# Signs transposed in pairs: sums on VectorE, copies on ScalarE, and a second norm in two parts, in an eight-core attention and feed-forward kernel

**Profile.** One profiled execution on the slowest core, in us unless ns is written; L12 is line 12 of the kernel. 1 busy time (PEld: TensorE's weight loads), 2 busy tenths in 40 slices (PEclk: granted clock), 3 DMA queues, 4 the chain that ended last, 5 costly groups with the idle time before them and its releaser, 6 DMA issues.

```text
span 1914.6 us, 38141 instructions; the slowest of 8 cores (1900.8 to 1914.6 us)
## 1 busy us (share of the span) xinstructions
PE 1679.5 (88%) x15872; PEld 812.9 (42%) x15872; DVE 890.9 (47%) x1635; ACT 1324.1 (69%) x1402; POOL 121.1 (6%) x171
## 2 busy tenths in 40 slices
PE   4547789889988998989989999999999999996797
PEld 2334444444444444444444444444444444443343
DVE  7798846643564337333373331733234422124533
ACT  4667854367547865778768987789899899996120
POOL 1010001100110001000010000200001100001000
PEclk8568889999999998999999999999999999998898
DMA  9877662413341335213362142432143411233002
GB/s 266 220 223 231 181 81 57 129 51 87 80 128 45 104 67 133 74 47 105 68 163 59 57 111 68 128 90 65 57 119 96 124 48 52 65 74 80 22 3 42
DMA packets 117465, 186.70 MB, mean 98 GB/s; under 512 B 12592, under 2 KB 92464, under 8 KB 117296
## 3 DMA queue, kind: packets, MB, share of 16 engines
q1 hardware_dynamic: 103472, 133.93, 25.0%
q10 hardware_dynamic: 9216, 33.56, 6.0%
q0 software_dynamic: 4608, 16.78, 5.7%
HBM read 134.81 MB, written 49.42 MB: 96 GB/s over the span
## 4 chain that ended last, share of the span: by engine, by line
PE 64%; ACT 12%; DVE 12%; issue 8%; DMA 2%; POOL 0%; ACTq 0%; SPq 0%; DVEq 0%; POOLq 0%
PE ps_f L636 18%; PE ps_av L583 15%; PE ps_f L622 15%; PE ps_s L558 14%; ACT PT L681 5%; ACT g L696 4%; DVE stat L743 2%; ACT L681 1%; ACT L696 1%; DVE w1r L880 1%; DVE hst L849 1%; DMA w1raw<-w_in 1%; DVE y_win L771 1%; DVE w2r L897 1%; DVE xr L814 1%
## 5 line engine op out<-in xcount | busy, mean ns | idle before, releaser
L681 ACT ACTIVATE PT<-ps_s 128x1024 bf16<-128x1024 f32 (+3 forms) x1152 | 1034.2, 950 | 392.0 <-PE ps_s L558 360.6
L622 PE MATMUL ps_f<-xn2f,w1r 128*128 128x512 bf16 x2048 | 495.1, 386 | 5.8 <-DVE hst L849 2.7
L636 PE MATMUL ps_f<-w2r,g 128*128 128x512 fp8e4 x2048 | 491.1, 381 | 0.0
L583 PE MATMUL ps_av<-vt,PT 128*128 128x65 bf16 x8288 | 376.3, 196 | 77.4 <-DVE y_win L771 44.5
L849 DVE TENSOR_SCALAR hst<-ps_f,stat 128x512 f32<-128x512 f32 x256 | 207.0, 809 | 437.9 <-PE ps_f L622 372.9
L583 PEld LDWEIGHTS ps_av<-vt,PT 128*128 128x128 bf16 x8288 | 296.6, 98 | 255.4 <-issue 214.4
L558 PE MATMUL ps_s<-kq,kt 64*128 64x512 bf16 x1792 | 313.1, 392 | 27.0 <-ACT PT L681 24.0
L622 PEld LDWEIGHTS ps_f<-xn2f,w1r 128*128 128x128 fp8e4 x2048 | 186.1, 99 | 202.1 <-issue 14.0
L636 PEld LDWEIGHTS ps_f<-w2r,g 128*128 128x128 bf16 x2048 | 183.4, 98 | 178.8 <-issue 3.3
L558 PEld LDWEIGHTS ps_s<-kq,kt 64*128 64x128 bf16 x1792 | 75.3, 93 | 258.0 <-issue 135.4
L860 DVE TENSOR_TENSOR o<-ps_f,al2b 128x512 f32<-128x512 f32 x64 | 44.2, 691 | 294.2 <-PE ps_f L636 294.1
(11 more groups left out here) (54 smaller groups left out, 837.8 us busy)
## 6 DMA issues: line engine op xcount, KB each, us to landing
vt<-scr_v SPq DMA_DIRECT2D x280, 130.0 KB, 2.1
xr<-x_in SPq DMA_DIRECT2D x64, 512.0 KB, 5.5
kt<-scr_k SPq DMA_DIRECT2D x224, 128.0 KB, 2.6
w1raw<-w_in ACTq DMA_DIRECT2D x32, 512.0 KB, 6.1
out<-xr SPq DMA_DIRECT2D x32, 512.0 KB, 2.9
w2raw<-w_in ACTq DMA_DIRECT2D x32, 512.0 KB, 6.1
out<-o POOLq DMA_DIRECT2D x32, 512.0 KB, 5.6
scr_v<-xn SPq DMA_DIRECT2D x7, 1040.0 KB, 8.2
```

Source lines behind the costliest of these rows:

```text
L583: mm = pe.matmul(ps_av[:, h, 66 * qb:66 * qb + 65], PT[s % 3][:, h, P * qb:P * (qb + 1)], values[:, 65 * h:65 * h + 65], start=(kc == 0 an ...
L622: mm = pe.matmul(ps_f[b], w1r[:, hc, c, :], xn2f[w % 2][:, c, :], start=(c == 0), stop=(c == 7))
L636: mm = pe.matmul(ps_f[b], g[:, k, P * t:P * (t + 1)], w2r[:, k, 512 * dh:512 * (dh + 1)], start=(k == 0), stop=(k == 31))
L681: exp = act.activation(PT[s % 3][:, :, c0:512], ps_s[s % 2][:, :, c0:512], AF.Exp, bias=-SHIFT, scale=0.125).then_inc(s_exp, 1)
```

**Old kernel.**

| what | value |
|---|---|
| median time, 3 runs | 1913.72 us (1911.5 to 1913.94) |
| the profiled execution: time, and span of its slowest core | 1916.14 us, 1914.6 us |
| TensorE matmuls busy | 1679.5 us, 88% of the span |
| ScalarE busy | 1324.1 us, 69% |
| VectorE busy | 890.9 us, 47% |
| TensorE busy from 0 to 50, 50 to 100, 100 to 150, 150 to 200 us | 20.3, 29.2, 20.3, 36.9 us |
| moved by DMA in the same stretches | 264, 233, 215, 232 GB/s |

**Computes.**

```python
x = x + layernorm(attention(layernorm(x)))       # x: (8, 4096, 1024) fp32
x = x + layernorm(ffn(layernorm(x)))

# attention: q = k = v = the normed rows, 16 heads of 64, causal softmax(q k / 8) v
# ffn:  w1 (4096, 1024), w2 (1024, 4096), both binarized row by row:
bw = mean(abs(w), axis=1, keepdims=True) * sign(w)
h  = gelu(x @ bw1.T + b1)                        # exact gelu
out = h @ bw2.T + b2
```

**Change tried.** Signs are written by ScalarE as fp8 (one byte), and two neighbours are taken as one bf16 word, so that a tile needs 4 transposes in place of 8 and half a PSUM bank. The copy out of PSUM is 512 words, made by ScalarE (Identity), and the two signs of a word stay beside each other in `w1r` and `w2r`: the matmuls read every second byte. All 64 sums of absolute values are taken by VectorE, none by ScalarE. So that the pairs match, the second norm writes its columns in the order even, odd within 256, and the rows of w1 and b1 are dealt out in pairs. The second norm's event `x1` (residual sum, then mean and variance) becomes two, `x1` and `x1s`. In `plan()` second-norm tiles are tried first in their early stages, VectorE's events are placed up to 1.3 us ahead (0.5 before), and the costs follow the new work.

```diff
 plan(), try_tiles:
-        open_ = [i for i, t in enumerate(tiles) if stage_of[t] < 4][:4]
-        for i in open_:
+        open_ = [i for i, t in enumerate(tiles) if stage_of[t] < 5][:4]
+        for early, i in [(True, i) for i in open_ if tiles[i][0] == "st"] + [(False, i) for i in open_]:
...
+            if early and st > 1:
+                continue
...
-                if at > pe + 0.1 or dve > pe + 0.5 or (w >= 2 and spot(sc_at)):
+                if at > pe + 0.1 or dve > pe + 1.3 or (w >= 2 and spot(sc_at)):
...
                 order.append(("x1", w, n % 4))
-                ready[t] = power(vector(ready[t], 3.1) + 0.1)
+                ready[t] = vector(ready[t], 1.45) + 0.1
                 stage_of[t] = 2
                 return True
...
+                order.append(("x1s", w, n % 4))
+                ready[t] = power(vector(ready[t], 1.75) + 0.1)
+                stage_of[t] = 3
+                return True
 plan(), try_prep:
                 order.append(("w1b", i) if i < 32 else ("w2t", (i - 32) // 4, (i - 32) % 4))
-                pe += 0.55
+                pe += 0.3
                 uses[b] += 1
-                banks[b] = vector(pe + 0.2, 0.7) + 0.1
+                act = max(act, pe + 0.2) + 0.55
+                banks[b] = act + 0.1
...
-                    and (i % 2 or dve <= pe + 1.2)):
+                    and dve <= pe + 1.3):
...
-                act = max(act, pe) + (1.95 if i % 2 else 0.92)
+                act = max(act, pe) + 0.92
+                vector(pe, 1.21)
 build_program:
+    w1_rows = w1_in.rearrange("(c i) p d -> c (i p) d", i=2).rearrange("c (q e) d -> c e q d", e=2)
...
-    w1r = sb("w1r", [P, 32, 8, P], SIGN)
-    w2r = sb("w2r", [P, 32, D], SIGN)
+    w1r = sb("w1r", [P, 32, 4, P, 2], SIGN)
+    w2r = sb("w2r", [P, 16, D, 2], SIGN)
+    w1w = w1r.rearrange("p h c r e -> p h (c r e)").bitcast(BF16)
+    w2w = w2r.rearrange("p k d e -> p k (d e)").bitcast(BF16)
...
-    sw = [xn2f[1][:, 2 * i:2 * i + 2, :].rearrange("p a q -> p (a q)") for i in range(4)]
+    sw = [xn2f[1][:, i, :].bitcast(SIGN) for i in range(4)]
+    sww = [xn2f[1][:, i, :] for i in range(4)]
 TensorE, f1 and f2:
-                        mm = pe.matmul(ps_f[b], w1r[:, hc, c, :],
+                        mm = pe.matmul(ps_f[b], w1r[:, hc, c // 2, :, c % 2],
...
-                                       w2r[:, k, 512 * dh:512 * (dh + 1)],
+                                       w2r[:, k // 2, 512 * dh:512 * (dh + 1), k % 2],
 TensorE, w1b (w2t alike):
-                    for a in range(8):
+                    for a in range(4):
                         tr = pe.transpose(ps_fb[b][:, P * a:P * (a + 1)],
-                                          sw[hc % 4][:, P * a:P * (a + 1)], ident)
+                                          sww[hc % 4][:, P * a:P * (a + 1)], ident)
 ScalarE:
+                elif name == "w1b":
+                    hc = ev[1]
+                    b, u = USE[ev]
+                    act.activation(w1w[:, hc, :], ps_fb[b][:, 0:512], AF.Identity
+                                    )._wait_ge(s_full[b], u + 1).then_inc(s_free[b], 1)
+                elif name == "w2t":
+                    dc, i = ev[1:]
+                    b, u = USE[ev]
+                    act.activation(w2w[:, 4 * i:4 * i + 4, P * dc:P * (dc + 1)],
+                                    ps_fb[b][:, 0:512].rearrange("p (a q) -> p a q", q=P), AF.Identity
+                                    )._wait_ge(s_full[b], u + 1).then_inc(s_free[b], 1)
 ScalarE, w1a (w2a alike):
-                    if hc % 2:
-                        act.activation(sw[hc % 4], w1raw[hc % 4], AF.Abs,
-                                       accum_out=alpha1[:, hc:hc + 1]).then_inc(s_w1a, 1)
-                        act.wait_ge(s_w1a, hc // 2 + 1)
-                    act.activation(sw[hc % 4], w1raw[hc % 4], AF.Sign).then_inc(s_w1s, 1)
+                    act.activation(sw[hc % 4], w1raw[hc % 4], AF.Sign, saturate=False).then_inc(s_w1s, 1)
                     if 1 <= hc < 29:
                         act.wait_ge(s_w1s, hc)
-                        act.wait_ge(s_w1r, (hc + 1) // 2)
+                        act.wait_ge(s_w1r, hc)
                         load_w1raw(hc + 3)
 VectorE:
+                elif name == "x1s":
+                    w, t = ev[1:]
+                    n = 4 * w + t
                     dve.wait_ge(s_x1, n + 1)
-                    mean_and_variance(xr[i % NX], mv2[t], ve2[t], s_ve2)
+                    mean_and_variance(xr[TILE[("st", n)] % NX], mv2[t], ve2[t], s_ve2)
...
-                    dve.tensor_scalar(out=xn[:, :, t, 1:P + 1],
-                                      in0=xr[i % NX].rearrange("p (a c) -> p a c", c=P),
+                    dve.tensor_scalar(out=xn[:, :, t, 1:P + 1].rearrange("p (c e) q -> p c e q", e=2),
+                                      in0=xr[i % NX].rearrange("p (c q e) -> p c e q", q=P, e=2),
...
-                elif name == "w1b":
-                    hc = ev[1]
-                    b, u = USE[ev]
-                    dve.tensor_copy(w1r[:, hc, :, :].rearrange("p c q -> p (c q)"), ps_fb[b], saturate=False
-                                    )._wait_ge(s_full[b], u + 1).then_inc(s_free[b], 1)
-                elif name == "w1a" and ev[1] % 2 == 0:
+                elif name == "w1a":
...
-                elif name == "w2a" and ev[2] % 2 == 0:
+                elif name == "w2a":
...
-                    dve.tensor_copy(w2r[:, 8 * i:8 * i + 8, P * dc:P * (dc + 1)],
-                                    ps_fb[b].rearrange("p (a q) -> p a q", q=P), saturate=False
-                                    )._wait_ge(s_full[b], u + 1).then_inc(s_free[b], 1)
```

More of the change, by code:

```diff
@@ L124, in try_tiles @@
                 if tiles[i - 4] not in steps_done:
+                    if early:
+                        continue
                     break
                 loaded[t] = steps_done[tiles[i - 4]] + (12.0 if pe < 150 else 6.0)
+            if early and st > 1:
+                continue
             if kind == "ln1":
@@ L139, in try_tiles @@
                 ready[t] = power(vector(at, 1.75) + 0.1)
-                stage_of[t] = 1
+                stage_of[t] = 3 if kind == "ln1" else 1
                 return True
-            if st == 1 and kind == "st":
-                if loaded[t] > pe or dve > pe + 0.5 or (w >= 2 and spot(sc_at)):
+            if st == 1:
+                if loaded[t] > pe or dve > pe + 1.3 or (w >= 2 and spot(sc_at)):
                     continue
                 order.append(("x1", w, n % 4))
-                ready[t] = power(vector(ready[t], 3.1) + 0.1)
+                ready[t] = vector(ready[t], 1.45) + 0.1
                 stage_of[t] = 2
                 return True
-            if st in (1, 2):
-                if i >= 8 and (stage_of[tiles[i - 4]] < 4 or xn_free[i % 4] > pe) or dve > pe + 0.5:
+            if st == 2:
+                if dve > pe + 1.3 or (w >= 2 and spot(sc_at)):
+                    continue
+                order.append(("x1s", w, n % 4))
+                ready[t] = power(vector(ready[t], 1.75) + 0.1)
+                stage_of[t] = 3
+                return True
+            if st == 3:
+                if i >= 8 and (stage_of[tiles[i - 4]] < 5 or xn_free[i % 4] > pe) or dve > pe + 1.3:
                     continue
@@ L153, in try_tiles @@
                 ready[t] = vector(ready[t], 0.82) + 0.2
-                stage_of[t] = 3
+                stage_of[t] = 4
                 return True
             b = bank()
-            if banks[b] > pe or (i and stage_of[tiles[i - 1]] < 4):
+            if banks[b] > pe or (i and stage_of[tiles[i - 1]] < 5):
                 continue
@@ L166, in try_tiles @@
             banks[b] = vector(pe + 0.2, 0.7) + 0.1
-            stage_of[t] = 4
+            stage_of[t] = 5
             steps_done[t] = pe + 1.0
@@ L196, in try_prep @@
             if (turned >= i - 3 and LOAD_AT + LOAD * (i + 1) <= pe and act <= pe + GATE
-                    and (i % 2 or dve <= pe + 1.2)):
+                    and dve <= pe + 1.3):
                 order.append(("w1a", i) if i < 32 else ("w2a", (i - 32) // 4, i % 4))
-                act = max(act, pe) + (1.95 if i % 2 else 0.92)
+                act = max(act, pe) + 0.92
+                vector(pe, 1.21)
                 sign_done[i] = act + 0.1
-                if i % 2 == 0:
-                    sign_done[i] = max(sign_done[i], vector(pe, 1.21) + 0.1)
                 signed += 1
@@ L529, in build_program @@
     s_w2r = sem("s_w2r")
-    s_w1a = sem("s_w1a")
-    s_w2a = sem("s_w2a")
     s_al2 = sem("s_al2")
@@ L656, in pe_program @@
                     pe.wait_ge(s_w2s, 4 * dc + i + 1)
-                    for a in range(8):
+                    for a in range(4):
                         tr = pe.transpose(ps_fb[b][:, P * a:P * (a + 1)],
-                                          sw[i][:, P * a:P * (a + 1)], ident)
+                                          sww[i][:, P * a:P * (a + 1)], ident)
```

(20 more changed lines are left out.)

**Forecast.** It took VectorE to bound the weight preparation and TensorE the kernel after 250 us; of VectorE's net 38 us, 21 were counted as saved, ScalarE level and second norm nothing, giving 1893 us, between 1872 and 1912.

**After the run.** Run time went down by 0.9%.

The changed kernel takes 1896.19 us (median; 1896.05 to 1898.21), the kernel before beside it 1913.83 us: a ratio of 0.991 (95% interval 0.990 to 0.993), 17.6 us less. Time and range were forecast well. The trace shows another way to them than the one forecast.

The account below looks back on a forecast made before the run.

Parts of the forecast that it names:

- The preparation gets shorter, and that comes off the end: Weight preparation: 21 us saved, nearly all coming off the end, because a fixed queue of matmuls follows it.
- VectorE decides there, and ScalarE stands level: Weight preparation: VectorE bounds it and loses some 38 us net; ScalarE swaps 33.7 us of Abs for 35 of copies.
- the 38 us that VectorE was relieved of: VectorE, first 245 us: loses 77.3 us of casts, gains 38.8 us of sums; a bit over half taken as saved.
- estimate 0.55: ScalarE's 64 copies of 512 elements: half a pass of 1,024, about 0.55 us each, 35 us in all.
- The second norm in two parts: I count nothing: Second norm: splitting it lets short VectorE work in between; nothing was counted for it.
- the forecast of -21: Whole kernel: 21 us saved, a bit over half of VectorE's net 38 us in the weight preparation.
- The strongest way to the other side: Feed-forward's 4,096 matmuls reading signs with a gap: at 10 ns each 41 us lost, about 1934 us; slower 0.10.

**Why the prediction was right in its time and wrong in its reason.**

**The main cause.** The kernel became 17.6 us faster because VectorE's work on the second norm, behind each window's attention, holds up the next window less. The attention output of a window stands in one buffer, `y_win`; the next window's first write into it stands in VectorE's order behind the four residual sums that read it, and TensorE waits for that write. Now the second norm's tiles are tried first, the residual sums stand apart from their statistics, and VectorE's events are placed up to 1.3 us ahead (the lead; 0.5 before). Between 300 and 1000 us this wait fell from 29.1 to 8.3 us, and in that stretch TensorE gained 22.6 us of work on the kernel before (from 1.3 behind to 21.3 ahead). With only these three edits put into the kernel before, the wait is 8.3 us too, the gain there 19.2 us, and the kernel takes 1897.6 to 1901.7 us. No part does it alone: the first two edits without the lead leave a wait of 19.0 us and gain 8.6 us there, the lead alone 22.8 and 7.4, the new preparation of the weights alone 29.9 and -4.2. In all eight variants, what TensorE gains from 300 to 1000 us lies within 4 us of what this wait loses. Outside that stretch this does not hold. In the whole change the wait grew from 11.5 to 20.1 us before 300 us, and behind 1000 us some 7 us are lost again, where all of TensorE's waits together grew from 55.6 to 62.7 us.

**"The preparation gets shorter, and that comes off the end."** This is the step that failed. The prediction expected 21 us from a shorter preparation. In the changed kernel it became longer: the last copy of w2, with which the preparation ends, came at 287 us (median of the cores) in place of 245. At 250 us TensorE was in fact some 17 us ahead, but it lost all of that by 300 us, where it waited for w2 and had done 1.3 us less work than in the kernel before; by 1000 us it was 21 us ahead. The gain that lasted arose behind the preparation, where the prediction had looked for none.

**"VectorE decides there, and ScalarE stands level."** Right as a mechanism; the size is open. With the weights' part alone VectorE was busy 175.8 us of the first 260 in place of 206.7, and ScalarE 175.6 in place of 174.7. The last copy came at 234 us, TensorE was 11.7 us ahead at 300 us, and the spans were 8.7 us shorter than in the trace of the kernel before (1896.7 against 1905.4), but 19.5 us shorter than those of the kernel before on the same chip. So the 38 us that VectorE was relieved of brought 0.23 to 0.51 us for each; the prediction had taken 0.55. When 64 sums as long as the casts were put back on VectorE and all else was left as it was, the last copy went to 264 us and the spans to 1926.3 us: 77 us of VectorE's time cost 29.6 us by the traces and 33.9 by the spans on the same chips, 0.38 to 0.44 us for each. ScalarE's copies took 0.60 and 0.62 us (estimate 0.55).

**"The second norm in two parts: I count nothing."** This term was put at zero, and most of the gain came by it: with the norm's two edits alone (tiles tried first, sums apart from statistics) the kernel took 1892.5 us, a ratio of 0.989 (0.986 to 0.991), as much as the whole change; the spans were 16.0 us under the trace of the kernel before. More than half of that, 10.7 us, was there at 300 us already, and which wait brought it is not shown: the wait for `y_win` fell only from 11.5 to 9.1 us by then. The profile of before had a row for the wait, which the prediction left unread. It is the idle time before the value products, 44.5 us of it put down to the writing of `y_win` over the whole run:

```profile
L583 PE MATMUL ps_av<-vt,PT 128*128 128x65 bf16 x8288 | 376.3, 196 | 77.4 <-DVE y_win L771 44.5
```

A wait behind a queue of work, some of which need not stand there, is what an order of events can change.

**The lead, on which the prediction said nothing.** It has two signs. On the kernel before, the lead alone gains: ratio 0.993 (0.991 to 0.996). In the whole change it loses: without it the kernel takes 1880.2 us, a ratio of 0.982 (0.980 to 0.984), against 1897.7 us and 0.991 with it on the same chip, 17.5 us. It does shorten the wait for `y_win` from 300 to 1000 us here too, from 15.1 to 8.3 us, but costs more before. In `plan()` the norm's tiles are tried ahead of the weights, and with the lead they are let into VectorE's queue turn after turn. For some 32 us, about 219 to 250 us, no tile of w2 is finished, and for as long around 92 to 125 us no tile of w1; TensorE runs out of allowed work between 250 and 300 us, where it is busy 37.5 to 44.2 us at a granted clock of 0.77 to 0.86, against 48.3 to 48.7 us at full clock without the lead. At 250 us both were some 17 us ahead of the kernel before; at 300 us the one without the lead was 17.8 ahead and the one with it 1.3 behind. That the late preparation is the lead's only way to cost time is not shown: when `plan()` was made to count the preparation at its old costs, the last copy came 26 us sooner, at 261 us, and the time was the same, 1896.4 us, with TensorE just as far behind at 300 us.

**The sum.** By the traces the spans of the parts are: the weights alone -8.7, the norm's two edits alone -16.0, both together -31.8, the lead on top +17.4, which makes -14.4 (1905.4 to 1891.0; the time, which goes by the slowest core, moved by 17.6). By the kernel before on the same chip they are -19.5, -20.8, -32.0 and +14.9, which makes -17.1. By either, the forecast of -21 lay close because two terms that it did not have, a gain and a loss, nearly cancelled: that is luck. Whether the two parts together bring more than their sum or less is not settled, since the two ways of counting differ in it.

**The strongest way to the other side**, a loss for matmuls that read every second byte, did not come: 379 ns is the median of the feed-forward's second product before and after, and its 2,048 matmuls take 491.1 us busy before and 489.8 after. The Trainium skill, page SBUF — State Buffer, section Door 1, says that consecutive accesses to one 16-byte line hit full bandwidth, and that int8 may so be strided by 16 for free. The trace agrees for one-byte signs at a stride of 2.

**What to carry to other kernels.**

A change with several parts can gain by one and lose by another, and a forecast of the right size proves no mechanism; run each part alone before the whole is trusted, since here the best kernel was the change with the lead put back to 0.5 us. A reference that runs on another chip, or once, can move such a part by 10 us. Where an engine works in one fixed order, look in the waits for readers that hold a single buffer, and let those readers go ahead of work that nobody waits for. How far ahead such work may be queued is to be checked beside what else needs that engine: the same lead of 1.3 us gained 13 us in one order and lost 17 us in another.

**What the runs showed that was not expected.**

- VectorE's pass that writes the norm's columns in the order even, odd, and so reads fp32 with a stride of 8 bytes, has a median of 810 ns, and 811 ns before with plain rows.
- The loads of w1 took 8.8 us to land where they took 6.3 before, those of w2 6.0 and 5.8 (medians of the eight cores). Only w1's rows are dealt out in pairs by the change. With the weights' part alone w1 took 8.6 us; with the second norm and lead alone, where w1 is read as before, 7.5; with the weights' part and 64 more sums on VectorE, where the rows are dealt out too, 7.4. How much of it is the rows' order and how much the company of other loads was not tried.
